# A decoder block on one core: masks and maxima on four strips of 32 rows, and queries and keys spread to head slots by transfers inside SBUF

## The chip, the cores and the metric

The kernel runs on one core of a Trainium2 chip. The core has five instruction streams: TensorE (PE in the profile; its weight loads are PEld), VectorE (DVE), ScalarE (ACT), GpSimd (POOL) and SyncE (SP, which here only issues DMAs). Each stream is executed in order, and the streams meet at semaphores. The metric is the device time of one execution in microseconds; the median of three runs is given.

## The reference

128 sequences of 64 tokens, 128 features, 16 heads of 8. A causal self-attention with rotary queries and keys, a cross-attention without softmax, a layer norm, and a feed-forward of eight experts of which each token takes one. All arithmetic is float32.

```python
# self-attention
qkv = x @ qkv_w.T + qkv_b                       # split into q, k, v of 16 heads of 8
q, k = apply_rope(q, cos, sin), apply_rope(k, cos, sin)
scores = einsum('bhqd,bhkd->bhqk', q, k) / sqrt(8)
scores = where(causal, finfo.min, scores)       # keys later than the query are masked
out = einsum('bhqk,bhkd->bhqd', softmax(scores), v)
h = out @ out_w.T + out_b
# cross-attention (no softmax), residual, layer norm
score = einsum('bhqd,bhkd->bhqk', Q, K) / dk    # Q of h, K and V of ctx
x1 = ln_g * norm(residual + (score @ V) @ wo.T + wo_b) + ln_b
# experts
assign = argmax(x1 @ centroids.T)
y = x1 + relu(norm(x1) @ w1[assign] + b1) @ w2[assign] + b2
out = sigmoid(x1 @ centroids[assign]) * y ...   # routed sum, residual
```

## The kernel before

**Tiling and stages.** The 8192 tokens are taken in 32 groups of 256 (four sequences, two tiles of 128 rows). Each engine runs a loop of rounds, and in each round it does one piece of several groups: `stage(g, k, op)` does `op` for the group k behind the round's number, so the pieces of up to nine groups are in flight, with two buffers of nearly everything. After these rounds come 71 blocks of 128 rows for the experts; they are not touched here.

**From x to the scores.** SP loads x (`xin`), the context (`cin`) and x once more for the residual (`xr`). PE turns the context (`ctx_turned`, L760) and then makes queries and keys (`queries_keys`, L666) into one bank. DVE adds the bias and multiplies with cosine and sine (`rotate`, L1399), swaps the halves of each head by a shuffle (`partners`, L1409), and POOL subtracts (`rotated`, L1898): `qk`, 128 feature rows by 256 tokens, for queries and for keys. The 16 heads lie in four strips of 32 rows, four heads to a strip. So that one product on a strip of 32 rows gives the scores of four heads side by side, ScalarE makes four copies of `qk` (`by_head`, L1055): copy i keeps the rows of the strips' i-th head and has zeros elsewhere (`ex`). The scores are then products of `qk` with `ex`, on tiles of 32 x 64 in four banks, one bank to a strip (`quad`).

**The maxima.** The scores are made twice. First in `max_scores` (L687, L695), with queries as rows, a mask added by four products of a 64-row identity with a bfloat16 mask (`negq_b`, 512 columns). DVE reduces them to row maxima (`row_max`, L1419). ScalarE and POOL split the negated maxima into a high and a low bfloat16 (`max_high` L1065, `max_low` L1905); PE turns them (`max_rows`, L709); ScalarE copies them four times, once to a head (`max_by_head`, L1043), into `shift`. Then in `scores` (L728, L733) with keys as rows: the products of keys and queries, and four products of `pick` with `shift`, 128 rows by 512 columns, which add the mask (upper 64 rows of both) and subtract the maxima (lower 64 rows). ScalarE takes the exponentials from the banks (`exp`, L1071), PE multiplies with the values (`weighted`, L747).

**Later pieces of a round.** `projected` (L778), x1 and its statistics on DVE (`x1_sum` L1452, `stats_x1` L1274 and L1277, which ends in `mv_T`), its inverse deviation on POOL (`std_x1`, L1924 to L1929, `ve_T` first), the cross-attention with `cross_output` (L855 to L862), its sum on DVE (`y_sum`, L1479), the second norm's power on POOL (`std_y`, L1948, `sc`), `x2_sum` on DVE (L1491), and the scatter of rows to their experts on POOL (L1993).

**What sets the order.** The order within a round is written out by hand in each engine's `one(g)`. PE: `max_scores`, x and x1 turned, cross keys and values, ranks, cross queries, `ctx_turned`, `queries_keys`, `attended`, `max_rows`, `projected`, `scores`, `cross_output`, `values_keys`, `weighted`, `values`, `weighted`. DVE has `x2_sum`, `x1_sum`, `stats_x1`, `rotate`, then `y_sum`, then `partners`. POOL has `std_x1`, a scatter, `std_x2`, `gain`, `rotated`, `offset_x1`, and, in its next round, `divide`, `std_y`, `max_low`. SP has per round one load of each kind (L514, L521, L528), and from its tenth round on for 16 rounds one load of expert weights (L507, L509) after them.

## Time and profile before

| | |
|---|---|
| runs | 589.67 us median of 3 (589.04 to 590.03) |
| profiled execution | 590.85 us, of which the span from the first to the last instruction is 588.6 us |
| busy share of the span | PE 92%, DVE 83%, ACT 83%, POOL 72% |
| granted clock of TensorE | 0.99 of full speed on average |

The span has three stretches: a start of some 40 us in which the pipeline fills, rounds of the groups until about 430 us, and the blocks of the experts. A busy share is an average over all three. What a change in the rounds is worth is read from the rounds: which wait ends last there.

### The profile page before, as it was taken

Reading aid. Unit: us, or ns where it says so; the run is one execution under the profiler, and the core shown is the slowest. Engines: PE = TensorE matmul, PEld = TensorE weight load, DVE = VectorE, ACT = ScalarE, POOL = GpSimd, SP = SyncE. Lnnn points to the kernel's source line nnn. Section 1 sums busy time; section 2 is a strip of 40 time slices with the busy share of each in tenths; the row PEclk is TensorE's granted clock in tenths of the full one; section 3 lists DMA queues with packets and bytes.
Section 4 is the critical chain, followed back from the end, with each engine's and each line's share of the span. In section 5 each row is a group of like instructions: output and inputs, shape, how many; then the busy total and the mean of one; then the engine's idle time right before and its main releaser. Section 6 shows DMA issues by size and latency. Waiting matters only on the chain.

```text
span 588.6 us, 25036 instructions
## 1 busy us (share of the span) xinstructions
PE 541.6 (92%) x7951; PEld 416.2 (71%) x7951; DVE 485.7 (83%) x1762; ACT 490.8 (83%) x1358; POOL 423.7 (72%) x820
## 2 busy tenths in 40 slices
PE   3789999999999999999999999997889899999994
PEld 2456766666666666666667666665588898899994
DVE  2877898999889899998899898987778777777773
ACT  2678878998888899988988888887689787899993
POOL 3223678888888888888888888877767666554553
PEclk9799999999999999999999999999999999999998
DMA  6511111212211123212121111111211222322210
GB/s 172 68 47 56 30 40 38 57 57 84 84 57 57 58 63 85 77 57 57 57 73 56 42 39 39 40 35 35 74 34 53 67 67 77 94 71 68 70 55 10
DMA packets 55182, 35.35 MB, mean 60 GB/s; under 512 B 14976, under 2 KB 50433, under 8 KB 55056
## 3 DMA queue, kind: packets, MB, share of 16 engines
q1 hardware_dynamic: 50160, 24.44, 15.9%
q0 software_dynamic: 4320, 8.66, 4.5%
q8 instruction: 68, 1.11, 0.8%
q10 hardware_dynamic: 576, 0.66, 0.3%
q14 instruction: 58, 0.48, 0.3%
HBM read 24.46 MB, written 9.74 MB: 58 GB/s over the span
## 4 chain that ended last, share of the span: by engine, by line
PE 39%; POOL 29%; DVE 15%; issue 11%; ACT 2%; DVEq 1%; SPq 1%; POOLq 1%; DMA 0%; ACTq 0%
PE side L946 8%; POOL expert_rows L1993 4%; PE side L931 4%; POOL pay L1965 4%; PE quad L931 4%; POOL on L1913 3%; POOL rs_T L1927 3%; POOL x L1936 3%; POOL sc L1948 2%; POOL yg L1953 2%; PE quad L695 2%; PE side L747 2%; PE side L666 2%; DVE pay L1491 2%; DVE stat_T L1274 2%
## 5 line engine op out<-in xcount | busy, mean ns | idle before, releaser
L2026 POOL DMA_INDIRECT out<-yo,rb x71 | 70.1, 988 | 59.9 <-DVE yo L1767 53.1
L1055 ACT ACTIVATE ex<-qk,cf 128x512 f32<-128x512 f32 x128 | 85.3, 716 | 0.8
L1419 DVE TENSOR_REDUCE mx<-quad 128x16 f32<-128x1024 f32 x64 | 75.3, 1218 | 9.0 <-PE quad L695 8.4
L946 PE MATMUL side<-w,hT 128*128 x568 | 76.7, 278 | 5.5 <-DVE hT L1561 3.8
L1993 POOL DMA_INDIRECT expert_rows<-pay,sli x64 | 68.7, 1073 | 13.0 <-issue 13.0
L946 PEld LDWEIGHTS side<-w,hT 128*128 128x128 f32 x568 | 69.0, 192 | 8.4 <-issue 8.2
L1071 ACT ACTIVATE prob<-quad 128x1024 f32<-128x1024 f32 x64 | 62.3, 1031 | 0.8 <-PE quad L733 0.7
L1551 DVE TENSOR_SCALAR xh<-rb 128x128 f32<-128x128 f32 x71 | 26.0, 368 | 26.5 <-issue 23.4
L747 PE MATMUL side<-prob,vau 128*32 128x64 f32 x2048 | 41.9, 222 | 3.9 <-issue 2.1
L1168 ACT COPY w1b<-w 128x512 f32 x71 | 43.6, 615 | 0.0
L1043 ACT ACTIVATE shift<-side,own_i 64x128 bf16<-64x128 f32 x128 | 36.0, 355 | 4.3 <-PE side L709 3.3
L747 PEld LDWEIGHTS side<-prob,vau 128*32 128x32 f32 x2048 | 31.9, 110 | 10.3 <-issue 2.7
L931 PE MATMUL quad<-xhT,w1b 128*128 128x128 f32 x288 | 38.2, 276 | 0.0
L666 PE MATMUL side<-xT,ws 128*128 128x256 f32 x128 | 36.1, 406 | 2.2 <-issue 1.0
L931 PE MATMUL side<-xhT,w1b 128*128 128x128 f32 x280 | 37.4, 276 | 0.3 <-DVE cnt L1588 0.3
L695 PE MATMUL quad<-ex,qk 32*64 32x256 f32 x1024 | 37.1, 395 | 0.4 <-issue 0.4
L1087 ACT COPY kv<-side 128x512 f32<-128x512 f32 x32 | 18.7, 585 | 20.9 <-PE side L808 20.9
L728 PE MATMUL quad<-ex,qk 32*64 32x256 f32 x1024 | 35.8, 387 | 0.0
L1146 ACT ACTIVATE xhT<-quad,gb 128x128 f32<-128x128 f32 x71 | 33.0, 465 | 3.3 <-PE quad L914 2.9
L1023 ACT COPY xT<-side 128x256 f32<-128x256 f32 x32 | 11.9, 372 | 28.3 <-PE side L657 28.3
L931 PEld LDWEIGHTS quad<-xhT,w1b 128*128 128x128 f32 x288 | 35.4, 193 | 0.1
L1965 POOL TENSOR_TENSOR pay<-ve,half 128x4 f32<-128x4 f32 x32 | 33.3, 1042 | 2.7
(270 smaller groups left out, 1637.1 us busy)
## 6 DMA issues: line engine op xcount, KB each, us to landing
rb<-expert_rows SPq DMA_DIRECT2D x71, 68.0 KB, 1.9
xin<-in_x SPq DMA_DIRECT2D x32, 128.0 KB
cin<-in_ctx SPq DMA_DIRECT2D x32, 128.0 KB
xr<-in_x SPq DMA_DIRECT2D x32, 128.0 KB, 2.2
w<-in_w1t SPq DMA_DIRECT2D x8, 256.0 KB, 3.2
w<-in_w2t SPq DMA_DIRECT2D x8, 256.0 KB, 3.2
out<-yo,rb POOLq DMA_INDIRECT x71
expert_rows<-pay,sli POOLq DMA_INDIRECT x64, 2.6
```

The source lines that it names most:

```text
L666: last = mm(BANK["queries_keys"][:, i * TG:(i + 1) * TG], w, xT[g.par][:, :], start=True, stop=True)
L695: last = mm(quad[64 * b:64 * b + 64, r_, 256 * j:256 * j + 256], qk[g.par][strip, 0, own], ex[g.par][strip, :, 1, own], start=False, stop= ...
L747: last = mm(to[32 * i:32 * i + 32, j, :, r_, :], vau[g.par][:, j, 4 * r_ + i, :], prob[g.par][:, r_, (4 * j + i) * SQ:(4 * j + i + 1) * SQ ...
L931: last = mm(HT[u][c // 2][:, (c % 2) * P:(c % 2 + 1) * P], w1b[u][:, c * P:(c + 1) * P], xhT[u][:, :], start=True, stop=True)
L946: last = mm(YB[u][:, 0:D], hT[u][:, c, :], w2[:, bass.ds(e, 1), c, :], start=c == 0, stop=c == FC - 1)
L1055: act(ex[g.par][:, i, :, :].rearrange("p a t -> p (a t)"), qk[g.par][:, :, :].rearrange("p a t -> p (a t)"), ACT.Copy, scale=own4[:, i:i + ...
L1071: act(prob[g.par][:, 2 * h_:2 * h_ + 2, :], quad[:, 2 * h_:2 * h_ + 2, :], ACT.Exp).then_inc(*ac_a.done(f"e{h_}"))
L1168: cp(w1b[u][:, :], w1[:, bass.ds(e, 1), :].rearrange("p e f -> p (e f)")).then_inc(*ffn["act_w1"].done("act_w1"))
L1419: v.tensor_reduce(mx[g.par][:, 2 * h_:2 * h_ + 2, :], quad[:, 2 * h_:2 * h_ + 2, :].rearrange("p r (h k) -> p r h k", k=SQ), AX.X, ALU.max ...
L1965: v.tensor_tensor(px[:, :, C_RS:C_A + 1], ve2[g.par][:, :, :], half[:, :].rearrange("p (j a) -> p j a", a=2), ALU.pow).then_inc(*po_r.done ...
L1993: v.indirect_dma_start(out=rows, out_offset=bass.IndirectOffsetOnAxis(ap=sli[g.par][:, j:j + 1], axis=0), in_=pay[g.par][:, j, :], in_offs ...
L2026: v.indirect_dma_start(out=o_rows, out_offset=bass.IndirectOffsetOnAxis(ap=number, axis=0), in_=yo[b.c % 4][:, :], in_offset=None, bounds_ ...
```

## The change

Rows of queries and keys are permuted so that inside each strip of 32 the four heads are interleaved: head i of a strip has rows i, i + 4, i + 8 and so on. The weights are permuted when their mean is subtracted, the tables of cosine and sine and the biases when they are loaded (eight loads of 32 rows and two others on ScalarE's queue, where there were two), and the shuffle swaps rows 16 apart.

The spreading leaves ScalarE. `by_head` is now four DMAs of SP per group, each from 32 rows of `qk` to the same rows of one of the four copies in `ex`, whose other rows are zeroed once at the start. They wait until `qk` of the group is there, and `max_scores`, `scores` and `rotated` wait for them. In SP's round x is now loaded first, and `by_head` stands last.

The masks are made by products on strips of 32 rows, one strip to a bank: per bank two products (one per half of the 64 positions) of `row_q` or `row_kk` with a mask of 32 columns that is read eight times over. `max_scores` has eight of them in place of four, and `scores` has eight of its own. `max_rows` makes the maxima of all strips in 128 rows, from `mt`, which holds both parts at each strip's own place, so that `max_high` and `max_low` each write twice. `max_by_head` becomes one copy, and `pick` spreads the heads: 16 products of a strip with 128 columns in place of four of 128 rows with 512.

SP, the last set-up loads and one round (names: `mk` to `b` are constants for later stages, `cin` the context, `xr` and `xin` x). Before:

```order
L498 DMA mk<-in_mask 128x64x16
L500 DMA gb<-in_lngb 128x16
L500 DMA b<-in_b1c 128x32
L500 DMA padt<-in_padc 128x136
L501 DMA b<-in_b2r 128x1024
L528 DMA cin<-in_ctx 128x2x128 [waits pe_cross_cT]
L521 DMA xr<-in_x 128x2x128 [waits dve_cross_x1]
L514 DMA xin<-in_x 128x2x128 [waits act_norm_x_n]
```

Now:

```order
L541 DMA ex<-qk 32x512 [waits pool_front_qk,pe_attention_s0,pe_scores_for_max_s0]
L541 DMA ex<-qk 32x512 x3
L500 DMA mk<-in_mask 128x64x16
L502 DMA gb<-in_lngb 128x16
L502 DMA b<-in_b1c 128x32
L502 DMA padt<-in_padc 128x136
L503 DMA b<-in_b2r 128x1024
L516 DMA xin<-in_x 128x2x128 [waits act_norm_x_n]
L530 DMA cin<-in_ctx 128x2x128 [waits pe_cross_cT]
L523 DMA xr<-in_x 128x2x128 [waits dve_cross_x1]
```

The four transfers to `ex` are new; the loads of x and of the context of the next round stand behind them and behind what follows them.

PE, from the context's product to `cross_output` in a middle round. Before:

```order
L760 MATMUL side<-cf,cin 128x128 x2
L666 MATMUL side<-xT,ws 128x256 x2
L844 MATMUL side<-q_0,mt_0 64x64 x8
L709 MATMUL side<-ident_b,mt 32x64 x4
L774 MATMUL side<-bo,ones_b 128x256
L778 MATMUL side<-wop,ont 128x128 x2
L728 MATMUL quad<-ex,qk 64x256 x16
L733 MATMUL quad<-shift,pick 128x512 x4
L855 MATMUL side<-bo,ones_b 128x304
L858 MATMUL side<-gc,xT_0 128x16 x2
L862 MATMUL side<-wcx,av 128x136 x2
```

Now:

```order
L787 MATMUL side<-cf,cin 128x128 x2
L678 MATMUL side<-xT,ws 128x256 x2
L871 MATMUL side<-q_0,mt_0 64x64 x8
L725 MATMUL side<-ident_b,mt 128x64 x4
L801 MATMUL side<-bo,ones_b 128x256
L805 MATMUL side<-wop,ont 128x128 x2
L743 MATMUL quad<-ex,qk 64x256 x16
L749 MATMUL quad<-early_q,row_kk 128x8x32 x8
L757 MATMUL quad<-shift,pick 128x2x64 x16
L882 MATMUL side<-bo,ones_b 128x304
L885 MATMUL side<-gc,xT_0 128x16 x2
L889 MATMUL side<-wcx,av 128x136 x2
```

Everything keeps its place; the four products with `pick` have become eight with the mask and sixteen with `pick`, and `max_rows` writes 128 rows.

The core of the diff:

```diff
+            def by_head(g):
+
+                first(sp, g, s_clear, 2)
+                wait(sp, pe_s, g.n - 2, "s3")
+                wait(sp, pe_a, g.n - 2, "s3")
+                wait(sp, po_f, g.n, "qk")
+                for i in range(4):
+                    sp.dma_start(ex[g.par][i:P:4, i, :, :], qk[g.par][i:P:4, :, :]).then_inc(d_by[g.par], 16)
+
             def one(g):
+                stage(g, 0, load_x)
                 stage(g, 2, load_ctx)
                 stage(g, 3, load_again)
-                stage(g, 0, load_x)
+                stage(g, 2, by_head)
...
-                    half_ = slice(64 * (r_ % 2), 64 * (r_ % 2) + 64)
-                    mm(quad[:, r_, :], ii[half_, :, :].rearrange("p b k -> p (b k)"), negq_b[half_, :],
-                       start=True, stop=False, tile_position=(64 * (r_ % 2), 0))
-                wait(pe, ac_f, g.n, "x3")
+                for h_ in range(2):
+                    for r_ in range(4):
+                        strip = slice(32 * r_, 32 * r_ + 32)
+                        mm(quad[:, r_, :].rearrange("p (x k) -> p x k", k=SQ)[:, :, 32 * h_:32 * h_ + 32],
+                           row_q[strip, h_, :, :].rearrange("p b q -> p (b q)"),
+                           late_k[strip, :].unsqueeze(1).broadcast_to((32, 4 * J, 32)),
+                           start=h_ == 0, stop=False, tile_position=(32 * r_, 0))
+                wait_dma(pe, d_by, g, 4)
...
-                        last = mm(BANK["max_rows"][64 + 32 * b:96 + 32 * b, j * SQ:(j + 1) * SQ],
-                                  mt[g.par][:, j, :, :, :].rearrange("p t r i -> p (t r i)"),
-                                  ident_b[:, 64 * b:64 * b + 64], start=True, stop=True,
-                                  tile_position=(0, 64 + 32 * b))
+                        last = mm(BANK["max_rows"][:, j * SQ:(j + 1) * SQ],
+                                  mt[g.par][:, b, j, :, :].rearrange("p r c -> p (r c)"),
+                                  ident_b[:, 64 * b:64 * b + 64], start=j == 0 and b == 0, stop=j == J - 1 and b == 1)
...
+                for h_ in range(2):
+                    for r_ in range(4):
+                        strip = slice(32 * r_, 32 * r_ + 32)
+                        mm(quad[:, r_, :].rearrange("p (x q) -> p x q", q=SQ)[:, :, 32 * h_:32 * h_ + 32],
+                           row_kk[strip, h_, :, :].rearrange("p b k -> p (b k)"),
+                           early_q[strip, :].unsqueeze(1).broadcast_to((32, 4 * J, 32)),
+                           start=False, stop=False, tile_position=(32 * r_, 0))
                 wait(pe, ac_s, g.n, "x")
-                for r_ in range(4):
-                    mm(quad[:, r_, :], pick[:, r_, :, :].rearrange("p b k -> p (b k)"),
-                       shift[g.par][:, :, :, :].rearrange("p j i q -> p (j i q)"), start=False, stop=True
-                       ).then_inc(*pe_a.done(f"s{r_}"))
+                for i in range(4):
+                    for r_ in range(4):
+                        strip = slice(32 * r_, 32 * r_ + 32)
+                        last = mm(quad[:, r_, :].rearrange("p (j i q) -> p j i q", j=J, i=4)[:, :, i, :],
+                                  pick[strip, i, :, :].rearrange("p b k -> p (b k)"),
+                                  shift[g.par][strip, :].rearrange("p (j q) -> p j q", j=J),
+                                  start=False, stop=i == 3, tile_position=(32 * r_, 0))
+                        if i == 3:
+                            last.then_inc(*pe_a.done(f"s{r_}"))
...
             def max_by_head(g):
 
-                first(ac, g, s_zero, 5)
                 wait(ac, pe_a, g.n - 2, "s3")
                 wait(ac, pe_s, g.n, "m")
-                for i in range(4):
-                    last = act(shift[g.par][64:128, :, i, :],
-                               BANK["max_rows"][64:128, 0:J * SQ].rearrange("p (j q) -> p j q", j=J), ACT.Copy,
-                               scale=own_i[64:128, i:i + 1])
-                last.then_inc(*ac_s.done("x"))
-
-            def by_head(g, part_):
-
-                first(ac, g, d_const, 16 * N_CONST)
-                wait(ac, pe_s, g.n - 2, "s3")
-                wait(ac, pe_a, g.n - 2, "s3")
-                wait(ac, po_f, g.n, "qk")
-                for i in part_:
-                    act(ex[g.par][:, i, :, :].rearrange("p a t -> p (a t)"),
-                        qk[g.par][:, :, :].rearrange("p a t -> p (a t)"), ACT.Copy, scale=own4[:, i:i + 1]
-                        ).then_inc(*ac_f.done(f"x{i}"))
...
-                act(mt[g.par][:, :, 0, :, :], mx[g.par][:, :, :].rearrange("p r (j i) -> p j r i", i=4), ACT.Copy,
-                    scale=-1.0).then_inc(*ac_f.done("hi"))
+                first(ac, g, s_clear, 2)
+                for b in range(2):
+                    last = act(mt[g.par][:, b, :, :, 8 * b:8 * b + 4],
+                               mx[g.par][:, :, :].rearrange("p r (j i) -> p j r i", i=4), ACT.Copy, scale=-1.0)
+                last.then_inc(*ac_f.done("hi"))
...
-                stage(g, 1, by_head, (0, 1))
                 stage(g, 2, max_by_head)
-                stage(g, 1, by_head, (2, 3))
             i0, i1 = 4 * SQ + D, 4 * SQ + D + P
             ac.dma_start(ws[:, :, :], wself).then_inc(d_wself, 16)
             ac.dma_start(cf[:, i0:i1], consts[:, i0:i1]).then_inc(d_ident, 16)
-            ac.dma_start(cf[:, 0:i0], consts[:, 0:i0]).then_inc(d_rope, 16)
-            ac.dma_start(bc[:, :], bcol).then_inc(d_rope, 16)
+            for r_ in range(4):
+                own = slice(32 * r_, 32 * r_ + 32)
+                ac.dma_start(cf[own, 0:4 * SQ], consts[own, 0:4 * SQ].rearrange("(i m) c -> m i c", i=4)
+                             ).then_inc(d_rope, 16)
+                ac.dma_start(bc[own, 0:4], bcol[own, 0:4].rearrange("(i m) c -> m i c", i=4)).then_inc(d_rope, 16)
+            ac.dma_start(cf[:, 4 * SQ:i0], consts[:, 4 * SQ:i0]).then_inc(d_rope, 16)
+            ac.dma_start(bc[:, 4:6], bcol[:, 4:6]).then_inc(d_rope, 16)
...
-                    v.tensor_tensor(ws[:, 0:5:2, :], ws[:, 0:5:2, :],
-                                    M[0][:, 0:3 * D].rearrange("p (a d) -> p a d", d=D), ALU.subtract
-                                    ).then_inc(s_centre, 1)
+                    for i, w in enumerate((WQP, WKP)):
+                        v.tensor_tensor(w.rearrange("p (r m i) -> p r i m", r=4, i=4),
+                                        ws[:, 2 * i, :].rearrange("p (r i m) -> p r i m", r=4, i=4),
+                                        M[0][:, i * D:(i + 1) * D].rearrange("p (r i m) -> p r i m", r=4, i=4),
+                                        ALU.subtract)
+                    v.tensor_tensor(WV, WV, M[0][:, 2 * D:3 * D], ALU.subtract).then_inc(s_centre, 1)
...
-                                 [p ^ (HD // 2) for p in range(32)]).then_inc(*dv_f.done("sh"))
+                                 [p ^ 16 for p in range(32)]).then_inc(*dv_f.done("sh"))
...
+            for k in range(2):
+                v.memset(mt[k][:, :, :, :, :], 0.0)
+            v.memset(row_q[:, :, :, :], 0.0)
+            v.memset(row_kk[:, :, :, :], 0.0)
+            v.memset(ex[0][:, :, :, :], 0.0).then_inc(s_clear, 1)
...
-                wait(po, ac_f, g.n - 2, "x3")
+                wait_dma(po, d_by, g.back(2), 4)
...
-                v.tensor_tensor(mt[g.par][:, :, 1, :, :], mx[g.par][:, :, :].rearrange("p r (j i) -> p j r i", i=4),
-                                mt[g.par][:, :, 0, :, :], ALU.add).then_inc(*po_f.done("lo"))
+                for b in range(2):
+                    last = v.tensor_tensor(mt[g.par][:, b, :, :, 8 * b + 4:8 * b + 8],
+                                           mx[g.par][:, :, :].rearrange("p r (j i) -> p j r i", i=4),
+                                           mt[g.par][:, b, :, :, 8 * b:8 * b + 4], ALU.add)
+                last.then_inc(*po_f.done("lo"))
...
+            v.memset(ex[1][:, :, :, :], 0.0).then_inc(s_clear, 1)
```

## Rows read from the trace of the kernel before

**Rows 1.** Windows: us, busy us (instructions) of each engine, clock, DMA share, GB/s.

```profile
200.00:300.00 100.00, 96.99 (x1709) 68.29 (x1703) 90.68 (x329) 88.74 (x252) 87.24 (x185) 1.00 0.23 67
```

**Rows 2.** Chain of waits: start, length in us, engine, tile, line.

```profile
144.67 0.97 PE quad L733 x4
...
195.47 0.22 POOL ve_T L1924
```

**Rows 3.** Timeline of POOL: start, us, line, operation, tiles, shapes, idle before.

```profile
188.08 1.26 POOL L1898 TENSOR_TENSOR qk<-t__0 128x512 f32<-128x512 f32 x1
...
200.57 1.26 POOL L1898 TENSOR_TENSOR qk<-t__1 128x512 f32<-128x512 f32 x1
...
204.79 0.25 POOL L1905 TENSOR_TENSOR mt<-mx,mt 128x32 bf16<-128x32 f32 x1
...
207.97 0.22 POOL L1924 TENSOR_SCALAR ve_T<-mv_T 128x2 f32<-128x2 f32 x1 [0.68 <-DVE mv_T L1277]
```

**Rows 4.** Timeline of PE in the same round.

```profile
190.69 0.38 PE L760 MATMUL side<-cf,cin 128*128 128x128 f32 x2
...
194.66 1.04 PE L733 MATMUL quad<-shift,pick 128*128 128x512 bf16 x4
195.53 0.29 PE L855 MATMUL side<-bo,ones_b 128*128 128x304 bf16 x1
...
196.41 0.73 PE L862 MATMUL side<-wcx,av 128*128 128x136 f32 x4 [0.24 <-ACT av L1115]
...
199.28 0.61 PE L687 MATMUL quad<-negq_b,ii 64*128 64x512 bf16 x4
```

**Rows 5.** Timeline of SP's DMA queue, the issues of one round.

```profile
182.08 0.37 SPq L521 DMA_DIRECT2D xr<-in_x  x1
182.49 0.47 SPq L514 DMA_DIRECT2D xin<-in_x  x1
183.00 0.47 SPq L507 DMA_DIRECT2D w<-in_w1t  x1
183.51 0.43 SPq L528 DMA_DIRECT2D cin<-in_ctx  x1
```

**Rows 6.** Groups of ScalarE, 100 to 400 us: busy us, mean ns, idle before.

```profile
L1055 ACT ACTIVATE ex<-qk,cf 128x512 f32<-128x512 f32 x96 | 64.1, 715 | 0.6
```

**Rows 7.** Groups of PE, 100 to 400 us.

```profile
L747 PE MATMUL side<-prob,vau 128*32 128x64 f32 x1504 | 30.7, 222 | 2.0 <-issue 1.9
L695 PE MATMUL quad<-ex,qk 32*64 32x256 f32 x768 | 27.3, 388 | 0.4 <-issue 0.4
```

**Rows 8.** DMA issues: KB each, median us from issue to landing.

```profile
xr<-in_x SPq DMA_DIRECT2D x32, 128.0 KB, 2.2
w<-in_w1t SPq DMA_DIRECT2D x8, 256.0 KB, 3.2
```

**Rows 9.** Timeline of SP's DMA queue, the start.

```profile
6.07 2.87 SPq L493 DMA_DIRECT2D wop<-in_wself  x4
...
22.27 5.02 SPq L500 DMA_DIRECT2D gb<-in_lngb  x1
```

**Rows 10.** Timeline of DVE in the round of rows 3 and 4.

```profile
197.28 0.47 DVE L1479 TENSOR_TENSOR y<-side,xn 128x304 f32<-128x304 f32 x1 [0.37 <-PE side L862]
...
197.95 0.73 DVE L1409 STREAM_SHUFFLE t__1<-t__1 128x512 f32<-128x512 f32 x1
```

**Rows 11.** The line of `qk`: ns least/median/most, first and last start.

```profile
L1898 POOL TENSOR_TENSOR qk<-t__0 x16: 1258/1263/1275, 16.2 to 389.2; 128x512 f32<-128x512 f32 x16
L1898 POOL TENSOR_TENSOR qk<-t__1 x16: 1252/1259/1285, 19.3 to 402.7; 128x512 f32<-128x512 f32 x16
```

**Rows 12.** Timelines of PE and POOL, groups 2 and 4.

```profile
27.93 0.42 PE L760 MATMUL side<-cf,cin 128*128 128x128 f32 x2
...
32.80 1.27 POOL L1898 TENSOR_TENSOR qk<-t__0 128x512 f32<-128x512 f32 x1 [2.92 <-PE quad L733]
...
60.16 1.27 POOL L1898 TENSOR_TENSOR qk<-t__0 128x512 f32<-128x512 f32 x1
```

More of the change, by code:

```diff
@@ L174, in decoder_kernel @@
         ws = sb("ws", [P, 6, D])
-        WQ, WQR, WK, WKR, WV, WO = (ws[:, i, :] for i in range(6))
+        WQP, WKP, WV, WO = (ws[:, i, :] for i in (1, 3, 4, 5))
         wcx = sb("wcx", [P, 4 * D + E])
@@ L207, in decoder_kernel @@
         nkf = sb("nkf", [P, SQ])
-        negq_b = sb("negq_b", [P, 512], BF16)
-        own16 = sb("own16", [P, 16])
-        own32 = sb("own32", [P, 2, 16])
-        own_i = sb("own_i", [P, 4])
-        own_r = sb("own_r", [P, 4])
-        ii = sb("ii", [P, 2, SQ], BF16)
+        own_s = sb("own_s", [P, 32])
+        sel = sb("sel", [P, 2, 4])
+        ends = sb("ends", [P, 2, 2])
+        late_k = sb("late_k", [P, 32], BF16)
+        early_q = sb("early_q", [P, 32], BF16)
+        row_q = sb("row_q", [P, 2, 2, SQ], BF16)
+        row_kk = sb("row_kk", [P, 2, 2, SQ], BF16)
         wop = sb("wop", [P, D])
         pick = sb("pick", [P, 4, 2, SQ], BF16)
-        shift = two("shift", [P, J, 4, SQ], BF16)
+        shift = two("shift", [P, J * SQ], BF16)
         ident_b = sb("ident_b", [P, P], BF16)
@@ L246, in decoder_kernel @@
         mx = two("mx", [P, 4, J * 4])
-        mt = two("mt", [P, J, 2, 4, 4], BF16)
+        mt = two("mt", [P, 2, J, 4, 32], BF16)
         prob = two("prob", [P, 4, 512])
@@ L362, in decoder_kernel @@
         d_c = [sem(f"dma_ctx{i}") for i in range(2)]
+        d_by = [sem(f"dma_by_head{i}") for i in range(2)]
         d_s = [sem(f"dma_scatter{i}") for i in range(2)]
@@ L721, in scores @@
                     free(g, f"scores{r_}")
-                wait(pe, ac_f, g.n, "x3")
+                wait_dma(pe, d_by, g, 4)
                 for j in range(J):
@@ L998, in masks @@
             def masks():
-                ac.wait_ge(d_rope, 32)
+                ac.wait_ge(d_rope, 16 * N_ROPE)
                 cp(bvx[:, :], bc[:, 5:6].broadcast_to((P, P)))
-                cp(pick[0:64, :, :, :].rearrange("p c b k -> p (c b) k"),
-                   identf[0:64, 0:64].unsqueeze(1).broadcast_to((64, 8, SQ)))
-                ac.wait_ge(d_const, 16 * N_CONST)
-                for i in range(2):
-                    cp(shift[i][0:64, :, :, :].rearrange("p j i q -> p (j i) q"),
-                       nkf[0:64, :].unsqueeze(1).broadcast_to((64, 4 * J, SQ)))
-                cp(tri_b[:, :], trif)
-                cp(negq_b[:, :].rearrange("p (h k) -> p h k", k=SQ),
-                   nqf[:, :].unsqueeze(1).broadcast_to((P, 512 // SQ, SQ))).then_inc(s_masks, 1)
+                ac.wait_ge(s_clear, 2)
+                ac.wait_ge(s_zero, 3)
+                for to, e in ((row_q, 1), (row_kk, 0)):
+                    for h_ in range(2):
+                        own = slice(32 * h_, 32 * h_ + 32)
+                        act(to[:, h_, :, own], own_s[:, :].unsqueeze(1).broadcast_to((P, 2, 32)), ACT.Copy,
+                            scale=ends[:, 0, e:e + 1])
+                    other = slice(32 - 32 * e, 64 - 32 * e)
+                    cp(to[:, e, :, other], own_s[:, 31 * e:31 * e + 1].unsqueeze(1).broadcast_to((P, 2, 32)))
+                ac.wait_ge(d_const, 16 * N_CONST)
+                for r_ in range(4):
+                    strip, part_ = slice(32 * r_, 32 * r_ + 32), slice(32 * (r_ % 2), 32 * (r_ % 2) + 32)
+                    act(late_k[strip, :], nqf[strip, part_], ACT.Identity, bias=ends[strip, 1, 1:2])
+                    act(early_q[strip, :], nkf[strip, part_], ACT.Identity, bias=ends[strip, 1, 0:1])
+                cp(tri_b[:, :], trif).then_inc(s_masks, 1)
             def norm_x(g):
@@ L1210, in _ @@
             ac.dma_start(cf[:, i0:i1], consts[:, i0:i1]).then_inc(d_ident, 16)
-            ac.dma_start(cf[:, 0:i0], consts[:, 0:i0]).then_inc(d_rope, 16)
-            ac.dma_start(bc[:, :], bcol).then_inc(d_rope, 16)
+            for r_ in range(4):
+                own = slice(32 * r_, 32 * r_ + 32)
[4 more added lines that the diff above has]
+            ac.dma_start(bc[:, 4:6], bcol[:, 4:6]).then_inc(d_rope, 16)
             ac.wait_ge(s_pool, 1)
```

39 lines of the change are left out of this document (16 added, 23 removed).

## The prediction

> **What bounds the kernel now.** I read the page's busy shares, the windows, the chain of waits, and then the timelines of POOL, PE, DVE and SP around 190 us, where one round repeats with little change. The windows say that PE is busy 96.99 of 100 us at full clock [rows 1]; from that alone one would call the kernel PE bound and pay out every matmul taken away. The chain says something else: its last piece of PE work in this stage ends at 144.67 + 0.97 us, and from there to the stage's end it runs through POOL and DVE only [rows 2]. POOL starts a round's variance work (`ve_T`), goes without a pause to the power of `std_y` (`sc`), DVE answers with `x2_sum`, `x1_sum` and their statistics, and POOL starts `ve_T` again. From 195.47 to 207.97 that is 12.50 us [rows 2, 3], and PE's 97% only just fits into it. In the last step POOL is idle for 0.68 us [rows 3]: the one slack of this loop.
>
> In what follows E(n) is the moment when POOL has finished `qk` of group n: E(14) = 188.08 + 1.26 = 189.34 and E(15) = 201.83 [rows 3]. The reader should set against it PE's context product of the next group, `ctx_turned(15)` at 190.69 [rows 4]: 1.35 us after E(14). Its load had been issued at 183.51 [rows 5], six microseconds before E(14). So nothing tied the context load to `qk`.
>
> **What the change removes.** ScalarE loses the four spreading products, 64.1 us of busy time over 24 groups or 2.7 us a group [rows 6], and three of its four copies of the maxima. None of it is on the chain, so alone it buys nothing in a steady round. PE loses four products by `pick` of 512 columns (194.66 to 195.53, 0.87 us) and four mask products (0.61 us) [rows 4]. It gains 8 + 8 mask products of 256 columns and 16 `pick` products of 128, all on strips of 32 rows. None of these shapes is in the trace. The nearest rows are products on small tiles that run beside each other: 30.7 us / 1504 = 20.4 ns each for L747 and 27.3 / 768 = 35.5 ns for L695 [rows 7]. I take the first for the short ones and the second for the masks: 16 x 20.4 + 8 x 35.5 = 0.61 us for what now stands in `scores`, with 0.49 to 0.85 as bounds. PE saves about 0.3 there and 0.3 at the masks of `max_scores`.
>
> POOL's second `max_low` and ScalarE's second `max_high` are small: POOL's falls into the 0.68 us slack, and if that were gone it would cost its own 0.25 us a round [rows 3]. The new memsets stand ahead of the first statistics, which wait for the load of x; if that does not cover them they cost their length once, which the bounds of the start take in.
>
> **What the change adds.** The four transfers of `by_head(n)` are issued by SP, and SP waits for E(n) first. SP is in order, and the listing shows what stands behind that wait: the x load of group n+3, then the context load of group n+1. That load was free before; now it cannot be issued until E(n), plus four transfers, plus one load. PE in turn needs it: `ctx_turned(n+1)` precedes `queries_keys(n+1)`, from which DVE and POOL make `qk` of n+1. This is a new closed loop, once per round:
>
> E(n) to the context in SBUF: SP wakes (0.05), four issues and the x load at 0.51 from start to start (183.00 to 183.51 [rows 5]) less 0.1 for the first, then 2.2 from issue to landing (the `xr` row, a load of the same size [rows 8]) and 0.05 to PE: 4.75 us. For the issue I take 0.51, since that is what all loads of the steady round cost. The other bound is 2.87 / 4 = 0.72, of the four 32-row loads at the start [rows 9]. The Trainium skill, "DMA: Bandwidth & Descriptors", section "Why a DMA increments its semaphore by 16 and not by 1", says that a DMA gets as many engines up to 16 as divide the outermost dimension of both sides, and that for fewer the issuing sequencer writes the missing increments itself; by that the new transfers, 32 rows on both sides, stay at the short price (the round 13.6), and at the long price it would be 14.4. The trace agrees: the long issues are those whose source has 4 outermost.
>
> Context to E(n+1): PE from 190.69 to the end of `cross_output` at 196.41 + 0.73 = 197.14, 6.45; less its 0.24 idle, less 0.87, plus 0.61: 5.95 [rows 4]. DVE's `y_sum` follows 0.14 later and stands ahead of `partners` in DVE's order: 197.28 to the shuffle's end at 197.95 + 0.73 = 198.68, 1.40 [rows 10]. Then 0.1 and POOL's `qk` of 1.26 [rows 3]. Together 8.85.
>
> Sum: 4.75 + 8.85 = 13.6 us a round, over the 12.50 of the old loop, which then has slack. PE waits about two of them at `ctx_turned`. In 16 of the rounds a weight load stands between `by_head` and the x load: one more issue, 14.1.
>
> The start. Before, E(0) is 16.2 + 1.26 = 17.46 [rows 11]. The third x load now comes ahead of the first context load (0.51), and ScalarE issues ten small loads where it had two, so its first product is later: I add 1, bounds 0.5 and 2.5. Groups 1 and 2 then each take 4.75 plus the 6.14 from context to `qk` seen in group 2 (27.93 to 32.80 + 1.27 [rows 12]), so E(2) = 18.5 + 21.8 = 40.3. Ahead of the context load of group 3 stand the five set-up loads, one of which held SP for 5.02 [rows 9]: 7.1 with the other four at 0.51. E(3) = 40.3 + 4.75 + 7.1 + 6.1 = 58.2, E(4) = 71.8. Before, E(4) was 60.16 + 1.27 = 61.43 [rows 12].
>
> From E(4) to E(31) there are 27 rounds: 11 x 13.6 + 16 x 14.1 = 375.2, so E(31) = 447.0 where it was 402.7 + 1.26 = 403.96 [rows 11]. What follows E(31) holds no context load and stays. The profiled execution took 590.85, so the sum is 590.85 + 43 = 633.9. The median shown, 589.67, is 1.2 less: I forecast **633 us**.
>
> **The rivals.**
> *Hidden transfers (0.06).* The context arrives in time all the same, the POOL loop keeps its 12.50, and what PE saves counts only in the ten rounds or so before the chain leaves PE [rows 2]: 0.6 each at the most, 6 in all; I take 4 and with the 1.2 come to 585.7, **586 us**, faster. It decides at 4.75 or 3.65: with 12.50 - 8.85 = 3.65 us or less from E(n) to the context, the old loop stays longest. For it: the DMA engines were busy 0.23 of the time [rows 1]. Against it: 2.2 us of landing and five issues alone are 4.6. The Trainium skill, "DMA: Bandwidth & Descriptors", "Rules for kernel authors", says that a DMA issued early and waited for late hides its fixed cost, which would give this time; the trace agrees only for loads whose issue nothing holds back, such as the context load of 183.51.
>
> *Dearer transfers (0.15).* Each issue takes 0.72, or the landing takes 3.2 like the weight loads' [rows 8], because 256 KB per round go ahead in the same queue. Either adds about 0.95 a round: 633 + 30 = **663**, both 690. For it: nothing in the trace moves data from SBUF to SBUF.
>
> *Strips one after another (0.09).* L733 runs 512 columns in 0.87 / 4 = 0.22 us; at that rate and without overlap the new products in `scores` take 8 x 0.109 + 16 x 0.054 = 1.74 where I have 0.61. Over 31 rounds 35 us: **668**. Against it L695, whose strips do overlap.
>
> **How the numbers follow.** The forecast has 0.70. Its own bounds: issue at 0.41 (182.08 to 182.49 [rows 5]), the strips at 0.49 and no loss at the start give 612; the upper ends of strips and start with some queueing, 650. With part of the dearer case the range is 610 to 664, leaving out the hidden case, both dear prices together and most of the last case. About 0.2% is what a measurement of this kernel can tell from no change. Faster 0.05, within that 0.01, slower 0.94.
>
> **What would show it.** SP: the context load of group n+1 issued about 2.5 us after E(n), no longer seven before its use. PE: each round about 2 us idle before `ctx_turned`, released by the DMA of `cin`. POOL: `ve_T` every 13.6 us, 14.1 in the weight rounds, POOL's idle share up. The chain through SP, the `cin` DMA, PE, DVE, POOL. The new products: about 0.6 us together in `scores`. It would be wrong if PE did not wait for `cin`, if the round stayed at 12.5, or if the new products took over a microsecond.

## The result and the profile after

The changed kernel takes 778.16 us (median of 8 runs, 775.52 to 779.41) where the kernel before takes 589.86 us: a ratio of 1.3187 with a 95% interval of 1.3167 to 1.3207. The forecast was 633 us with 610 to 664 as range. Direction and place were right, the size was not: the round grew from 12.5 to 17.7 us, and to 19.4 where a weight load is issued, instead of 13.6 and 14.1.

First the page of the changed kernel: busy time and share of each engine, the clock in fortieths of the span, and the chain of waits by engine.

```profile
PE 577.6 (75%) x8719; PEld 452.7 (59%) x8719; DVE 489.6 (63%) x1765; ACT 389.7 (50%) x1176; POOL 435.5 (56%) x853
...
PEclk9989899988788878888888888899889999999998
...
PE 36%; POOL 21%; SPq 12%; DMA 12%; DVE 9%; issue 6%; ACTq 1%; ACT 1%; DVEq 1%; POOLq 1%
```

The same chain of the kernel before:

```profile
PE 39%; POOL 29%; DVE 15%; issue 11%; ACT 2%; DVEq 1%; SPq 1%; POOLq 1%; DMA 0%; ACTq 0%
```

SP's queue and the DMA, with about 1% of the old chain, now hold 24%. The clock row has mostly 8s in the middle; in [rows 1] the clock was full. Next the page's costliest groups (busy time and mean ns of one | idle time ahead of them and its releaser) and two rows of its DMA issues (KB each, us from issue to landing).

```profile
L787 PE MATMUL side<-cf,cin 128*128 128x128 f32 x64 | 20.9, 428 | 153.7 <-DMA cin<-in_ctx 153.7
L1470 DVE TENSOR_TENSOR x<-side,xr 128x256 f32<-128x256 f32 x31 | 13.2, 424 | 168.6 <-PE side L805 168.6
L1950 POOL TENSOR_SCALAR ve_T<-mv_T 128x2 f32<-128x2 f32 x32 | 7.1, 222 | 187.1 <-DVE mv_T L1300 187.0
...
ex<-qk SPq DMA_DIRECT2D x128, 64.0 KB, 1.9
...
cin<-in_ctx SPq DMA_DIRECT2D x32, 128.0 KB, 2.8
```

The first row is the wait that was forecast, at over twice its size: 153.7 us, 4.8 a round. The next two are the key to the rest. DVE waits 168.6 us at `x1_sum` for PE's `projected` (L805), and POOL 187.1 us at `ve_T` for the statistics of that sum. The new loop of the prediction counted neither wait. One round shows the order, from E(27) = 519.05 + 1.27 = 520.32. The timelines give start, duration, and in brackets the idle time before and what ended it; SP first, then PE, DVE and POOL.

```profile
520.40 2.38 SPq L541 DMA_DIRECT2D ex<-qk  x4
522.83 0.58 SPq L516 DMA_DIRECT2D xin<-in_x  x1
523.45 0.47 SPq L530 DMA_DIRECT2D cin<-in_ctx  x1
```
```profile
525.66 0.69 PE L787 MATMUL side<-cf,cin 128*128 128x128 f32 x2 [4.61 <-DMA cin<-in_ctx]
...
529.27 0.61 PE L805 MATMUL side<-wop,ont 128*128 128x128 f32 x4
```
```profile
530.02 0.42 DVE L1470 TENSOR_TENSOR x<-side,xr 128x256 f32<-128x256 f32 x1 [4.90 <-PE side L805]
...
530.88 0.30 DVE L1300 BATCH_NORM_AGGREGATE mv_T<-stat_T 128x2 f32<-128x6 f32 x2
...
533.75 0.72 DVE L1427 STREAM_SHUFFLE t__0<-t__0 128x512 f32<-128x512 f32 x1
```
```profile
519.05 1.27 POOL L1921 TENSOR_TENSOR qk<-t__1 128x512 f32<-128x512 f32 x1
...
531.37 0.22 POOL L1950 TENSOR_SCALAR ve_T<-mv_T 128x2 f32<-128x2 f32 x1 [5.27 <-DVE mv_T L1300]
...
536.48 1.26 POOL L1921 TENSOR_TENSOR qk<-t__0 128x512 f32<-128x512 f32 x1
```

The context is on PE 5.34 us after E(27). From there the prediction followed `cross_output`, `y_sum` and the shuffle, which ends at 534.47. But `qk` starts at 536.48, two microseconds later and without a bracket: the shuffle is not what it waits for. POOL is in order, and it began its row only at 531.37, when `projected`, `x1_sum` and the statistics had come; from `ve_T` to the end of `qk` it works 6.37 us with no pause of note, as before [rows 3]. So the longer branch from the context runs through `projected`.

The windows put PE's clock beside it (busy time of the engines, then the granted clock, DMA share and GB/s): during the old work, the pause, the stretch from the context to `projected`, and after.

```profile
519.00:521.00 2.00, 2.00 (x14) 1.42 (x12) 2.00 (x3) 1.19 (x4) 2.00 (x4) 1.00 0.00 0
521.10:525.60 4.50, 0.00 (x0) 0.00 (x0) 3.18 (x17) 1.14 (x7) 4.14 (x13) 1.00 0.36 117
525.70:529.90 4.20, 4.20 (x39) 3.12 (x45) 0.00 (x0) 0.85 (x3) 0.41 (x1) 0.61 0.06 20
529.90:537.00 7.10, 6.82 (x194) 5.02 (x195) 6.54 (x25) 4.54 (x13) 5.06 (x10) 1.00 0.12 34
```

PE does nothing for 4.5 us, and in the stretch behind the pause the clock granted is 0.61 on average: most of it ran at the lower level, 1.2 GHz. Over the same stretch it is 0.50 to 0.64 in each of the 27 rounds below. That stretch lies on the chain. The Trainium skill, "TensorE: Matmul & The Clock Gate", section "HAM oscillation — how this bites in real kernels", tells of a kernel that waits for a DMA in every tile and so begins every tile at the lower level; the 0.61 here agrees.

All 27 rounds from E(4) to E(31), cut at the same places in the timelines, means in us; each column is the time from the event of the column before it. Sixteen hold a weight load, E(8) to E(24). The rows below the first two are of the experiments that follow.

| kernel, rounds | E to issue of context | to `ctx_turned` | to end of `projected` | to `ve_T` | to E | round |
|---|---|---|---|---|---|---|
| after, 16 with weights | 3.79 | 3.12 | 4.63 | 1.49 | 6.37 | 19.41 |
| after, 11 others | 3.18 | 2.32 | 4.48 | 1.49 | 6.25 | 17.72 |
| before_wait, 16 | 0.07 | 2.20 | 2.74 | 1.49 | 6.36 | 12.88 |
| filler, 16 | 4.05 | 3.09 | 3.36 | 1.49 | 6.37 | 18.36 |
| filler, 11 | 3.21 | 2.61 | 2.87 | 1.49 | 6.25 | 16.43 |
| weights_ahead, 16 | 3.34 | 2.42 | 4.51 | 1.49 | 6.38 | 18.13 |
| one_transfer, 16 | 1.72 | 3.17 | 4.37 | 1.49 | 6.38 | 17.13 |
| one_transfer, 11 | 1.22 | 2.38 | 3.47 | 1.49 | 6.26 | 14.81 |

### The profile page after: what moved, and what is told of

It reads as the page before. It is cut to its first block, busy times and chain, and to the rows that moved or that the text cites. A ratio compares the mean times of both kernels' runs of the same rounds, so it can differ in the third digit from the quotient of the medians.

```text
span 773.5 us, 26555 instructions
## 1 busy us (share of the span) xinstructions
PE 577.6 (75%) x8719; PEld 452.7 (59%) x8719; DVE 489.6 (63%) x1765; ACT 389.7 (50%) x1176; POOL 435.5 (56%) x853
## 4 chain that ended last, share of the span: by engine, by line
PE 36%; POOL 21%; SPq 12%; DMA 12%; DVE 9%; issue 6%; ACTq 1%; ACT 1%; DVEq 1%; POOLq 1%
DMA cin<-in_ctx 11%; SPq L541 9%; PE side L973 7%; PE side L678 7%; POOL qk L1921 5%; PE side L871 4%; POOL expert_rows L2019 4%; PE quad L958 4%; POOL pay L1991 3%; PE side L958 3%; PE side L787 3%; PE side L805 3%; POOL rs_T L1953 2%; POOL yg L1979 2%; SPq L516 2%
## 5 line engine op out<-in xcount | busy, mean ns | idle before, releaser
L787 PE MATMUL side<-cf,cin 128*128 128x128 f32 x64 | 20.9, 428 | 153.7 <-DMA cin<-in_ctx 153.7
L1470 DVE TENSOR_TENSOR x<-side,xr 128x256 f32<-128x256 f32 x31 | 13.2, 424 | 168.6 <-PE side L805 168.6
L1950 POOL TENSOR_SCALAR ve_T<-mv_T 128x2 f32<-128x2 f32 x32 | 7.1, 222 | 187.1 <-DVE mv_T L1300 187.0
L787 PEld LDWEIGHTS side<-cf,cin 128*128 128x128 f32 x64 | 9.2, 198 | 166.0 <-DMA cin<-in_ctx 165.7
L1101 ACT COPY cxT<-side 128x256 f32<-128x256 f32 x32 | 11.9, 373 | 137.2 <-PE side L787 137.2
L678 PE MATMUL side<-xT,ws 128*128 128x256 f32 x128 | 58.1, 605 | 0.5 <-issue 0.5
L1074 ACT CAST shift<-side 128x128 bf16<-128x128 f32 x32 | 8.5, 266 | 77.6 <-PE side L725 77.6
L743 PE MATMUL quad<-ex,qk 32*64 32x256 f32 x1024 | 41.0, 435 | 0.2 <-issue 0.2
L678 PEld LDWEIGHTS side<-xT,ws 128*128 128x128 f32 x128 | 37.0, 318 | 6.5 <-issue 1.1
L871 PEld LDWEIGHTS side<-q,mt 64*64 64x64 f32 x480 | 26.6, 208 | 22.0 <-issue 22.0
```

The costliest lines, as they stand in the source:

```text
L678: last = mm(BANK["queries_keys"][:, i * TG:(i + 1) * TG], w, xT[g.par][:, :], start=True, stop=True)
L787: last = tr(BANK["ctx_turned"][:, j * P:(j + 1) * P], cin[g.par][:, j, :], identf)
L871: last = mm(at("attended", g)[strip, own], mt2[g.par][strip, b, j, :], q2[g.par][strip, own], start=True, stop=True, tile_position=(64 * c ...
```

## Experiments on the loss

My theory: the context load behind `by_head` closes a loop through `projected` and POOL's row; the half clock and the weight loads lengthen it. Rivals: the transfers' own traffic, the strips, or the predicted branch with dearer parts.

**The context load out of the loop** (ctx_early).
```
-                stage(g, 2, load_ctx)
+                stage(g, 1, load_ctx)
```


> The changed kernel with the context load of a group issued one round earlier, ahead of the wait for qk instead of behind it. Theory (the whole loss goes through the context load that stands behind by_head in SP's queue): the loop E(n) to E(n+1) no longer holds a load, PE finds the context in SBUF, the round is the old 12.5 us again and the time is 583 to 597 us, the start a little longer than before. Rival (a good part of the loss is the new transfers' traffic, the slot products or other work of the change itself): the round stays above 13.5 us and the time above 615.

Measured 601.86 us, ratio 1.0194 (1.0176 to 1.0212). The rounds are 12.52 again, and PE has no wait ahead of the context:
```profile
238.33 0.38 PE L787 MATMUL side<-cf,cin 128*128 128x128 f32 x2
```
So 176 of the 188 us hang on the place of one load; transfers and strips as such are cheap. It is 5 us above the range: E(2) to E(3) still took 24 us, with this among the waits (us in total, times, longest):
```profile
DVE pen L1723 <- DMA mk<-in_mask: 10.3, 1, 10.3
```
The mask is loaded once, behind `by_head` of group 2, and DVE's row stands still until it is there. The changed kernel has the same 10.3. **loads_ahead** puts these loads and the weights ahead of `by_head` too.
```
+                late_loads(g.n)
                 stage(g, 2, by_head)
-            rounds(one, NG + 3, early=late_loads)
+            rounds(one, NG + 3)
```


> The changed kernel with the context load a round early and the set-up and weight loads ahead of by_head too; the orders of the engines as they were. Theory (the 10 us that the early context load alone still lost between E(2) and E(3) are the mask and its neighbours, issued behind by_head of group 2): E(3) comes at about 48 us instead of 58 and the time is 590 to 595 us. Rival (the start is late for the context or the slower first groups): 598 to 604 us.

Measured 591.85 us, ratio 1.003 (1.0019 to 1.0041); E(3) at 47.5 us instead of 58.0. The two moves of loads give back all but 2 us.

**Which branch closes the loop** (proj_first, before_wait). The first puts `projected` ahead of the context on PE (the waits on its bank follow); the second leaves the kernel before as it is and adds a wait to the context load.
```
+                stage(g, 5, projected)
                 stage(g, 2, ctx_turned)
```


> The changed kernel with the product projected put ahead of ctx_turned in PE's order, so that x1_sum, its statistics and POOL's ve_T no longer wait for the context. Theory (the round of the changed kernel closes from the context through projected, x1_sum, stats_x1 and POOL's 6.4 us from ve_T to the end of qk, a path that the prediction left out): only the predicted path from the context through cross_output, y_sum and the shuffle is left, 9.5 to 10.2 us instead of 12.3, the round falls by about 2.2 us to 15.0 to 15.7 (16.4 to 17.1 with a weight load), the time to 705 to 730 us. Rival (the excess over the prediction is transfers and clock alone, and the predicted path is the one that closes the loop): projected's place does not matter, 765 to 785 us.

Measured 722.58 us, 56 less. The branch that was predicted is now the one that releases `qk`:
```profile
344.58 1.28 POOL L1921 TENSOR_TENSOR qk<-t__0 128x512 f32<-128x512 f32 x1 [0.22 <-DVE t__0 L1427]
```
```
                 wait(sp, pe_t, g.n - 2, "cT")
+                wait(sp, po_f, g.n - 1, "qk")
```


> The kernel before with one wait more: SP waits for qk of the group before ahead of each context load; no transfers, no other change. The context then lands about 2.3 us after E(n). Theory (the path from the context through projected, x1_sum, stats_x1, ve_T to qk closes the loop): 2.3 + 3.2 + 1.5 + 6.4 = 13.4 us a round instead of 12.5, time 605 to 620 us. Rival (the path of the prediction, 8.85 us from context to E): 2.3 + 8.85 = 11.2 us is below the old round of 12.5, nothing changes, 588 to 593 us.

Measured 603.83 us, ratio 1.0234 (1.0213 to 1.0256). PE pauses only 0.93 us for the context here, the clock stays up, and POOL waits for the statistics behind `projected`:
```profile
223.14 0.44 PE L761 MATMUL side<-cf,cin 128*128 128x128 f32 x2 [0.93 <-DMA cin<-in_ctx]
```
```profile
227.37 0.22 POOL L1925 TENSOR_SCALAR ve_T<-mv_T 128x2 f32<-128x2 f32 x1 [1.01 <-DVE mv_T L1278]
```
This prices the branch at full clock: 2.74 + 1.49 + 6.36 = 10.59 us from context to E, against the predicted 8.85. By 8.85 the added wait would have cost nothing. I had expected 3.2 for the 2.74; the time is 1.2 us under the forecast range.

**The clock** (filler): products on ones fill the pause.
```
+                if g.n > CT:
+                    for _ in range(32):
+                        mm(BANK["ctx_turned"][:, TG:2 * TG], ones_b[:, :], ...)
                 wait_dma(pe, d_c, g)
```


> The changed kernel with 32 products of 256 columns on ones, into a part of the bank that nobody reads, put on PE ahead of the wait for the context, so that PE works through most of the pause. Theory (PE's granted clock falls to half behind the pause, and that lengthens the stretch from the context to the end of projected from 3.2 to 4.6 us): the stretch takes about 3.2 us again, the round falls by 1.2 to 1.5 us and the time to 732 to 750 us. Rival (the half clock falls into work that others hide): the stretch gets shorter but the round does not, 770 to 785 us.

Measured 748.91 us, 29 less. PE still waits, but briefly, and the stretch behind it has the full clock (PE's timeline, then the window):
```profile
485.45 0.44 PE L791 MATMUL side<-cf,cin 128*128 128x128 f32 x2 [1.18 <-DMA cin<-in_ctx]
```
```profile
485.40:488.40 3.00, 2.95 (x47) 2.35 (x54) 0.11 (x1) 0.91 (x3) 0.32 (x1) 1.00 0.09 29
```
Work that computes nothing made the kernel 4% faster. In the settled rounds at full clock the stretch from the context to the end of `projected` takes 2.7 us, as in before_wait, so the changed products do not lengthen it. In 9 of the 27 rounds the clock still fell, so 29 us is a lower bound of its price.

**Weight loads and issues** (weights_ahead, one_transfer). The first issues the weight load ahead of `by_head`; the second issues one of the four transfers only.
```
                 stage(g, 3, load_again)
+                late_weights(g)
                 stage(g, 2, by_head)
```


> The changed kernel with each weight load put ahead of by_head in SP's queue instead of behind it, so that nothing but the x load stands between the transfers and the context load. Theory (the 16 rounds with a weight load take 19.4 us where the others take 17.7, because the weight load adds its issue and 256 KB ahead of the context): those rounds fall to about 17.7 us, the time by 16 x 1.6 = 26 us to 746 to 760 us. Rival (the rounds differ by something else, such as the clock): 770 to 782 us.

Measured 757.75 us, 20 less. The 16 rounds fall from 19.41 to 18.13; what is left over 17.72 is by the table 0.16 of issue, 0.10 of landing, 0.03 to the end of `projected` and 0.13 in POOL's stretch.
```
-                for i in range(4):
+                for i in range(1):
```


> The changed kernel with only the first of the four transfers of by_head; the other three head slots keep their zeros, so that part of the scores is left out. Theory (every microsecond that SP spends between E(n) and the context load is a microsecond of the round): three issues of 0.62 us less, the context load is issued 1.3 us after E(n) instead of 3.1, each round falls by 1.8 us and the time by 31 x 1.8 = 56 us to 712 to 732 us. Rival (another path is close behind, so that the round falls by less than half of it): above 748 us.

Measured 701.06 us, 77 less, more than either side expected. In the 11 rounds without weights the context load is issued 1.96 us earlier, and the stretch to `projected` is shorter by 1.01 as well: in 5 of these 11 rounds it ran at full clock, in none of them before. A microsecond in the loop cost about one and a half.

**Do the terms add up** (three_terms, three_terms_b). Both combine proj_first, filler and weights_ahead; the second has its filler elsewhere:
```
                 free(g, "projected")
+                if OUT_WHOLE <= g.n < NG - 4:
+                    for _ in range(28):
```


> The changed kernel with three edits at once that were made singly before: projected ahead of ctx_turned, the filler products on PE in the pause, and the weight loads ahead of by_head. The by_head transfers and the context load behind them stay. Theory (path, clock and weight loads are all that the prediction's round lacked, beside 0.75 us of dearer issues): 5.5 us from E(n) to the context and the predicted 8.85 from there, 14.4 us a round; with E(4) at about 83 us, 27 x 14.4 and the 185 us behind E(31) that is 657, 648 to 672 us. Rival (a further term is missing, for instance in PE's new products or in DVE): 685 us or more.

Measured 778.76 us: the run missed, by a fault of its own. The filler stood behind a wait for `x1_sum` and so began when the context was already there:
```profile
446.93 3.67 PE L785 MATMUL side<-ones_b 128*128 128x256 bf16 x32 [1.62 <-DVE x L1476]
450.43 0.38 PE L793 MATMUL side<-cf,cin 128*128 128x128 f32 x2
```


> As three_terms, but with 28 filler products ahead of projected instead of behind x1_sum (there they stood in the way: PE began them when the context had already landed, 3.7 us a round). In three_terms the stretch from the context to E took 7.8 to 8.0 us at full clock, without projected's 0.9 in it, so the predicted 8.85 was right for its own path. Theory (the three terms are the whole miss): 5.6 us to the context, perhaps 0.3 more behind x1_sum, and 7.9 from there, 13.5 to 13.9 us a round from group 5 to 28; 83 + 27 x 13.7 + 185 = 638, 628 to 655 us, near the predicted time. Rival (a fourth term): above 670 us.

Measured 682.79 us, rounds of 15.03: missed again. The context was issued at 329.72 and could start about 2.2 us later, but PE began at 333.39. The filler ran on until `projected` at 331.97, and the context's product then waited for `x1_sum` to free the bank that it shares with `projected` in this order, not for the DMA:
```profile
333.39 0.41 PE L789 MATMUL side<-cf,cin 128*128 128x128 f32 x2 [0.71 <-DVE x L1476]
```
So the total settles nothing. One term it does settle: from that start to E it takes 7.86 us at full clock, with `projected` moved ahead. In the kernel before, the two lines of `projected` take 0.66 from their start to the next product's:

```profile
192.89 0.28 PE L774 MATMUL side<-bo,ones_b 128*128 128x256 bf16 x1
193.01 0.61 PE L778 MATMUL side<-wop,ont 128*128 128x128 f32 x4
193.55 1.12 PE L728 MATMUL quad<-ex,qk 32*64 32x256 f32 x32
```

Together 8.5, for a predicted 8.85: the sum was about right for its branch, and the branch was the wrong one.

## Experiments on what the change is worth

**masks_alone** keeps strips, slots and maxima, and lets ScalarE spread as before: the first line below goes from SP's row, the two others come back to ScalarE's.
```
-                stage(g, 2, by_head)
...
+                stage(g, 1, by_head, (0, 1))
                 stage(g, 2, max_by_head)
+                stage(g, 1, by_head, (2, 3))
```


> The changed kernel with the queries and keys spread by ScalarE as before (four scaled copies, with the mask of the new head slots) and no transfers between SBUF and SBUF: the masks and maxima on four strips alone. Theory (the slot products cost PE no more than they replace, and the POOL and DVE loop of 12.5 us still sets the round): 584 to 593 us, equal to the kernel before within about one per cent. Rival (part of the loss is in the strips themselves): 600 us or more.

Measured 593.69 us, ratio 1.0059 (1.0041 to 1.0077), rounds of 12.53: PE's savings lie beside the POOL loop. Of the 3.7 us that it is slower, 2.1 stand ahead of E(4). That calls for a shorter loop.

**loop_cut** puts `x1_sum` ahead of `x2_sum` (with `x1` in three buffers) and `projected` ahead of `max_rows`, on top of loads_ahead.
```
+                stage(g, 5, x1_sum)
+                stage(g, 5, stats_x1)
                 stage(g, 7, x2_sum)
```


> The changed kernel with the context load a round early, all other loads of SP ahead of by_head, and the old loop of POOL and DVE opened: x1 in three buffers, x1_sum and its statistics ahead of x2_sum in DVE's order, projected ahead of max_rows in PE's. Theory (with the context out of the loop, what is left is the old loop of 12.5 us; opened, POOL's own work of about 12.1 us a round is the next bound, and the first groups no longer wait for the mask): 27 x 0.4 = 11 us and about 9 us of the start less than with the early context load alone, 577 to 588 us, faster than the kernel before. Rival (the new order delays PE's max_rows and so the scores by as much as it gains): 590 us or more.

Measured 619.21 us, ratio 1.0523 (1.0456 to 1.059). The time falls on the rival's side, but the lines show another delay than its `max_rows`: at the head of DVE's row the sum waits for PE, `rotate` comes later, and PE then waits for `rotate`:
```profile
259.94 0.42 DVE L1471 TENSOR_TENSOR x<-side,xr 128x256 f32<-128x256 f32 x1 [1.48 <-PE side L806]
```
```profile
264.39 0.65 PE L775 MATMUL side<-prob,vau 128*32 128x64 f32 x32 [1.33 <-DVE t__1 L1418]
```
**early_reordered**, **before_reordered** and **masks_reordered** try a milder order on loads_ahead, on the kernel before and on masks_alone: `x1_sum` right behind `x2_sum`, `slots` and `counted` ahead of `turned_back`, `projected` ahead of `max_rows`.
```
                 stage(g, 7, x2_sum)
+                stage(g, 5, x1_sum)
+                stage(g, 5, stats_x1)
                 stage(g, 7, scaled_scores)
```


> The kernel loads_ahead with the old loop of POOL and DVE shortened, this time without a wait on PE at the head of DVE's row: DVE does slots and counted ahead of turned_back, and x1_sum with its statistics directly behind x2_sum; PE does projected ahead of max_rows. Theory (x1_sum then waits for nothing, ve_T comes 0.3 to 0.4 us earlier and POOL's own work of 12.1 to 12.2 us is the round): 27 x 0.35 = 9 us less than loads_ahead, 580 to 587 us, faster than the kernel before. Rival (the delayed statistics of x2, or pauses of PE with its clock at half, take it back): 590 us or more.

> The kernel before with the same three edits of the order on DVE and PE, and nothing of the change. Theory (its round of 12.50 us is the loop of POOL and DVE, with PE's 12.1 close behind): 0.3 us a round less, 579 to 585 us. Rival (at 97 per cent PE is the real bound): 588 to 592 us.

> The kernel masks_alone (strips and slots, with ScalarE spreading) with the same three edits of the order. Theory (with the old loop shortened, the strips' saving on PE still lies beside POOL's work, so that it is worth nothing against the reordered kernel before): 9 us less than masks_alone, 582 to 588 us, and not faster than the reordered kernel before. Rival (PE's saving counts once the loop is shorter): under 578 us.

Measured 588.54 us (ratio 0.9975, 0.9946 to 1.0004), 597.17 us (1.0103, 1.0066 to 1.0139) and 591.51 us (1.0018, 0.9992 to 1.0043). Both kernels with strips have rounds of 12.13 to 12.19 once settled, the one without has 12.59. None lies in its forecast range. All three lose time in the first eight groups: E(8) is 3.7 to 6.5 us later than in the same kernel with the old order, for a reason that stays open. So with this order the strips do count, 0.4 us a round, which I had not expected. **late_order** takes it from iteration 12 on only.
```
+                if g.n >= LATE_ORDER:
+                    stage(g, 4, max_rows)
```


> The kernel loads_ahead with the new order of DVE and PE of early_reordered only from iteration 12 on, the old order before it. Theory (the new order gave rounds of 12.13 us from group 13 on and lost 6.5 us over the first eight groups): 12.51 a round up to group 12, 12.14 from there to group 28, 5 to 6 us less than loads_ahead, 584 to 588 us, faster than the kernel before by over 0.2 per cent. Rival (the loss of the first groups only comes later, when PE falls behind after the switch): 589 us or more.

Measured 583.33 us, ratio 0.989 (0.9868 to 0.9912): 1.1% less than the kernel before, and just under the forecast range. The same window in before_reordered, then in late_order (PE, PEld, DVE, ACT, POOL, clock, DMA):
```profile
200.00:300.00 100.00, 96.16 (x1677) 67.51 (x1678) 88.50 (x324) 87.10 (x247) 87.28 (x184) 1.00 0.23 67
```
```profile
200.00:300.00 100.00, 94.01 (x1888) 70.28 (x1886) 92.02 (x336) 64.83 (x211) 92.14 (x202) 1.00 0.29 89
```
PE is less busy though more rounds fit, ScalarE is busy 22 us less in 100, and POOL and DVE do more.

## Why the prediction was wrong, step by step

- *The old loop and what hides the savings*: right. masks_alone and loads_ahead keep 12.5 us.
- *The new products in `scores`*: right. In ctx_early, at full clock, they run from 230.30 to the next product's start at 230.85: 0.55 us for the predicted 0.61. The rival of strips one after another falls.
- *The context load closes a new loop*: right, and nearly all of the loss; the rival of hidden transfers falls.
- *E(n) to the context, 4.75 and 5.25*: too small; 5.50 and 6.91. From start to start the first of the four issues takes 0.51 us and each of the next three 0.64, where I took 0.51 for all, and the x load behind them 0.62. I had argued for the short price from the number of DMA engines that the Trainium skill, "DMA: Bandwidth & Descriptors", section "Why a DMA increments its semaphore by 16 and not by 1", gives for 32 rows on both sides. The trace does not bear that conclusion out: besides the 0.64 here, the set-up loads of `wcx` and `gc`, whose issues took 0.43 and 0.44 before, take 0.74 and 0.68 in the changed kernel. What makes an issue long stays open. A weight load ahead cost 0.61 of issue, where I took 0.5, and 0.80 of later landing, which I had left to the dearer rival. That rival had this right, but its 663 to 690 us does not reach 778 either.
- *Context to E, 8.85*: the step that failed, by its path and by its clock; it took 12.49 and 12.22. The path: I followed one branch out of `ctx_turned` and did not ask what else of PE's row stands behind it. `projected` does; DVE and POOL in turn have `x1_sum` and `ve_T` ahead of `rotate` and `qk`. At full clock that is 10.59. The rows of the prediction held a sign of it: in the old round `qk` starts at 200.57 [rows 3], 1.89 us after the shuffle's end at 198.68 [rows 10], so there too it was POOL's row and not the shuffle that `qk` waited for.
- *PE waits about two microseconds*: it waits 4 to 6, and its clock falls. This is the clock of the failed step: the stretch to `projected` took 4.63 and 4.48 instead of 2.74, and no term of the sum held a clock below full. The right path alone would not have saved the forecast: proj_first, where the predicted branch closes the loop, still takes 722.58 us.
- *The start, 10 us*: E(4) at 83.4 for 71.8. E(0) comes 3.2 us later than before, not 1: ScalarE's ten issues hold it until 9.2 us, the third x load waits for its first product until 11.30, and the first context load, behind that, is issued at 11.74 instead of 8.98. E(2) to E(3) takes 24.2 for 17.9: I had counted the set-up loads as a delay of the context, and the chain runs through DVE's own wait for the mask. The three other rounds are 0.9 to 1.3 longer each.
- *What follows E(31) stays*: right. 773.5 - 588.9 = 184.6 us, as before.

The sum from 633.9: path 16 x 1.74 + 11 x 1.63 = 45.8; clock 16 x 1.89 + 11 x 1.74 = 49.4; E to context 16 x 1.66 + 11 x 0.75 = 34.8; start 11.6. That gives 775.5; the profiled execution took 775.84. The terms are chosen to cover the whole time, and that they add up therefore proves none of them, and the shares are readings of the trace. The runs show each cause singly, but no run removed path, clock and weight loads together without adding a wait.

## What to carry to other kernels

Where a transfer is put on an in-order queue behind a wait, ask which loads stand behind it, and then follow every consumer of the late load, not only the one that leads back to the wait: the loop closes by the longest branch, counted with all that stands ahead on each engine. If the new wait lets PE pause for some microseconds, price the stretch behind it at half clock as well (4 to 6 us of pause here, and 4.5 to 4.6 us for 2.7 behind it). Issue loads that wait for nothing ahead of the wait: here that took two lines and gave back 186 of 188 us. The Trainium skill, "DMA: Bandwidth & Descriptors", section "Rules for kernel authors", says to issue a DMA early and wait for it late; loads_ahead agrees.

## What the runs showed of the hardware

Four transfers of 64 KB from SBUF to SBUF took 0.51 us to issue for the first and 0.64 for each of the next, from start to start, and landed in 1.9 us, where the loads of 128 KB took 2.1 to 3.0. Products that computed nothing, set into a pause of 4.6 us, took 29 us off the kernel; the stretch behind the pause then had the full clock in 18 of 27 rounds, and in none without them. Issuing the context load 1.96 us earlier shortened the round by 2.9.
